# First layer's second pass: two softmax weights loaded as 8 rows and spread by TensorE, the x1 store placed later in SyncE's queue, and a new order

## The chip, the cores and the metric

The kernel runs on one core of a Trainium2 chip. Its time is the device time of one execution in microseconds (us); lower is better. Before the change three runs took 3746.01, 3746.02 and 3751.6 us, median 3746.02. One core has five engines that run beside each other, each with its own queue of instructions: TensorE (PE), VectorE (DVE), ScalarE (ACT), GpSimd (POOL) and SyncE (SP), which here only issues DMAs. They are ordered among each other by semaphores alone.

## The reference, cut to what matters

Four graph layers run over 100,000 nodes of 128 features and 25,000 edges sorted by their target. The first layer is an attention layer with 8 heads of 16 features:

```python
x = x + _L0_gnn_ref(h, edge_attr_64, src, dst, ...)      # h = relu(layernorm(x))
# inside it:
ex = jnp.exp(e - m[dst])
z = jax.ops.segment_sum(ex, dst, num_segments=N)
alpha = ex / z[dst]
msg = v[src] * alpha[:, :, None]
rst = jax.ops.segment_sum(msg, dst, num_segments=N)      # N x 8 x 16
rst = rst.reshape(N, H * D)
rst = rst + h @ Wres.T
```

Since the edges are sorted by target, the segment sum is a running sum along the edges: `agg[e] = keep[e] * agg[e-1] + new[e] * v[e]`. `new` is the edge's weight, and `keep` is zero where a new target begins and rescales the sum where the target stays. Both have one value for each head and edge, 8 rows; the 16 features of a head use the same value.

## The kernel before, in words

The program is a row of stages. Each ends with a barrier of all engines, after which the stage's semaphores are cleared. The stage that the change touches is the second pass of the first layer (lines 1552 to 1679, names that begin with `l0b_` and `l0m_`). Three things run in it side by side:

- **The edges**, 49 groups of 512. SP loads a group's `val` (the values v, 128 features x 512 edges), `keep` and `new` (each as 128 x 512: 8 rows read from DRAM by the DMA 16 times over, `by_head`), `own` and `xe`. DVE multiplies `val` by `new` (L1655) and runs the scan with `keep` (L1659). PE adds the residual (L1632, "RES") and turns the sums back to rows (L1640, L1642, "BACK"). DVE forms x1 (L1669, L1676, "X1"), and SP stores it (L1599, "ST").
- **Half of the nodes**, 49 blocks of 1024, class `NodeNorms` with names `l0m_`: load `x` (L817), statistics (L570, "N_STATS0"), a root in ACT and DVE (L749 to L753, L699 to L705), the norm in ACT (L845), turning and product in PE (L877, L883, L885, L889), the copy of x2 out of PSUM by ACT (L865, "N_X2"), second statistics (L570, L591, L920, L922, "N_STATS2"), second norm in ACT, and two stores (L823, L829).
- **POOL** writes the table `row_map` by 196 indirect DMAs (L1610), waits until they have landed, reads `maps_i` by 196 more (L1615), and waits for those. It waits for none of the other engines inside the stage, and no other engine waits for it until the barrier at the stage's end.

What sets the order is `pipeline`: each engine runs turns, one group a turn, and a table of numbers, `AT`, gives each step its place. The whole part of a number says how many groups behind the turn the step works (AGG=4.465: the group four back), the fraction its place among the engine's steps in the turn. Buffers are four deep (U=4), PSUM banks 0 and 1 belong to the node blocks, 4 to 7 to the edges, and 2 and 3 are free in this stage. The first 12 and the last turns are unrolled, and the 36 groups between run in a loop of nine passes. At SP every step can block all that stands behind it: the store of x1 waits for X1, a load waits until its buffer is free.

Of the kernel before, what the change touches and what calls it, by code (L numbers as in the profile page):

```python
# [19 lines left out]
P = 128  # L20
# [4 lines left out]
EG = EW * P  # L25
U = 4
# [6 lines left out]
ALU = mybir.AluOpType  # L33
# [101 lines left out]
def bass_gnn(nc, a, out):  # L135
# [34 lines left out]
    with ExitStack() as top:  # L170
# [1037 lines left out]
        with Phase(nc) as phase, ExitStack() as ctx:  # L1208
# [3 lines left out]
            def bufs(name, shape, dt=F32):  # L1212
                return [sb(f"l0_{name}{h}", shape, dt, ctx) for h in range(U)]
# [338 lines left out]
        with Phase(nc) as phase, ExitStack() as ctx:  # L1552
# [6 lines left out]
            def sems(name):  # L1559
# [3 lines left out]
            keep = bufs("keep", [P, EG])  # L1563
            new = bufs("new", [P, EG])
# [6 lines left out]
            loaded, loaded_x, stored = (sems(n) for n in ("loaded", "loaded_x", "stored"))  # L1571
# [6 lines left out]
            AT = dict(LOAD=2.531, LOADX=2.734, AGG=4.465, RES=5.713, BACK=6.237, X1=5.738, ST=4.673, N_LOAD=0.758,  # L1578
                      N_STATS0=3.594, N_NORM0=2.153, N_TURN0=6.038, N_RELU0=3.023, N_RES0=6.613, N_X2=3.190, N_ST1=6.622,
                      N_STATS2=6.232, N_NORM2=5.060, N_ST2=7.048, N_GUESS=1.208, N_REFINE=3.878)  # L1580

            @block.sync
            def _(sp):
                def load(i, h):
                    g = i * U + h
                    wait(sp, agg_done, g + 1 - U)
                    sp.dma_start(val[h][:, :], feature_rows(v_e, g)).then_inc(loaded[h], 16)
                    sp.dma_start(keep[h][:, :], by_head(ab_d[0], g)).then_inc(loaded[h], 16)
                    sp.dma_start(new[h][:, :], by_head(ab_d[1], g)).then_inc(loaded[h], 16)
# [36 lines left out]
            def _(pe):  # L1626
# [8 lines left out]

                def back(i, h):
# [9 lines left out]
                pipeline(pe, U, AT, groups, {"RES": residual, "BACK": back} | norms.tensor(pe))  # L1646

            @block.vector
            def _(v):
                norms.roots.clear(v)  # L1650

                def aggregate(i, h):
                    at, g = i * U + h + 1, i * U + h
                    v.wait_ge(loaded[h], 48 * (i + 1))
                    v.tensor_tensor(val[h][:, :], val[h][:, :], new[h][:, :], ALU.mult).then_inc(msg_ready, 1)  # L1655
                    v.wait_ge(msg_ready, at)
                    wait(v, rows_ready, at - U)
                    wait(v, agg_done, g)
                    v.tensor_tensor_scan(agg[h][:, :], keep[h][:, :], val[h][:, :], last_column(agg, h, g), ALU.mult,  # L1659
                                         ALU.add).then_inc(agg_done, 1)  # L1660
# [840 lines left out]
```

## Time and profile before

| | us |
|---|---|
| median of 3 runs | 3746.02 |
| profiled execution, its own time | 3744.62 |
| its span | 3742.9 |
| busy PE / DVE / ACT / POOL over the span | 2776.0 / 3035.9 / 2578.6 / 2487.5 |
| the stage's first instructions | 681.4 |
| the next stage's first instructions | 1273.7 |

The span is the time from the first to the last recorded instruction, the own time lies 1.7 us above it. Busy times are sums over the whole program, and each stage has a limit of its own, so they say little on a change within one stage; for that the rows below are taken from the stage itself. Lines are those of the kernel before (the diff adds ten, so L1659 becomes L1669, and so on).

### The profile page before, as it was taken

The page shows a single profiled execution, that of the slowest core. Times are in us where ns is not written, and L with a number is a line of the kernel's source. Part 1 is how long each engine was busy: PE and PEld are TensorE (multiplying, and loading weights), DVE is VectorE, ACT ScalarE, POOL GpSimd, SP SyncE. Part 2 cuts the span into 40 slices and gives each one's busy share as a digit, 9 for nine tenths or more (in the row PEclk, how much of TensorE's full clock was granted, in tenths as well). Part 3 has the DMA queues.
Part 4 walks back from the last instruction along what each step waited for, and adds up shares of the span by engine and source line. Part 5 has one row for each costly group of instructions (what it writes and reads, how often), then busy time and mean ns, then how long its engine had stood idle before and what let it go on. Part 6 is the DMA issues. An engine that isn't in the chain of part 4 may idle for free. (4 is left out here: it accounts for less than half of the span.)

```text
span 3742.9 us, 59581 instructions
## 1 busy us (share of the span) xinstructions
PE 2776.0 (74%) x15528; PEld 1873.4 (50%) x15528; DVE 3035.9 (81%) x6657; ACT 2578.6 (69%) x5830; POOL 2487.5 (66%) x2371
## 2 busy tenths in 40 slices
PE   3787774467888398889888689999947999899000
PEld 2444442345666266566666545445425777788000
DVE  5999997778999499999999689999967898688400
ACT  3899995567888488788878589999965777333000
POOL 4777772577777677777777377777703444777676
PEclk9999997788889699999999799999977999899555
DMA  4777775699988456666656468888846776899511
GB/s 135 259 257 265 261 260 171 191 238 268 290 292 302 146 188 203 204 203 202 207 198 206 172 219 282 288 286 289 283 159 224 259 266 228 324 392 385 185 44 41
DMA packets 389985, 867.46 MB, mean 232 GB/s; under 512 B 96472, under 2 KB 101242, under 8 KB 389826
## 3 DMA queue, kind: packets, MB, share of 16 engines
q1 hardware_dynamic: 329258, 775.15, 61.0%
q0 software_dynamic: 56448, 88.63, 8.7%
q10 hardware_dynamic: 4152, 2.28, 0.3%
q8 instruction: 44, 0.72, 0.1%
q14 instruction: 83, 0.68, 0.1%
HBM read 487.01 MB, written 381.99 MB: 232 GB/s over the span
## 5 line engine op out<-in xcount | busy, mean ns | idle before, releaser
L642 POOL DMA_INDIRECT l_xin<-t_n,maps_i x392 | 450.5, 1149 | 141.1 <-issue 118.9
L642 POOL DMA_INDIRECT l_xin<-in_x_dram,ends_i x392 | 421.2, 1075 | 161.2 <-issue 155.8
L1610 POOL DMA_INDIRECT row_map<-edge_row,scat_i x196 | 216.4, 1104 | 161.5 <-POOLq L81 94.3
L642 POOL DMA_INDIRECT l_xin<-t_x,maps_i x196 | 238.0, 1214 | 104.5 <-ACT l_nrm L609 58.3
L598 POOL TENSOR_TENSOR l2b_small<-l2b_small,half 128x4 f32<-128x4 f32 x98 | 98.4, 1005 | 307.1 <-DVE l2b_small L586 307.1
L1615 POOL DMA_INDIRECT maps_i<-row_map,ends_i x196 | 226.7, 1157 | 71.5 <-issue 65.6
L2372 POOL DMA_INDIRECT out_dram<-l_res,scat_i x196 | 197.3, 1006 | 81.9 <-issue 61.5
L2363 POOL DMA_INDIRECT l_xin<-t_n,maps_i x196 | 203.0, 1036 | 65.2 <-issue 65.2
L598 POOL TENSOR_TENSOR l1n_small<-l1n_small,half 128x8 f32<-128x8 f32 x98 | 176.8, 1804 | 29.8 <-DVE l1n_small L586 28.5
L845 ACT ACTIVATE l0n_n<-l0n_u,l0n_small 128x128 f32<-128x128 f32 x392 | 156.1, 480 | 33.1 <-DVE l0n_small L705 33.1
L2390 ACT ACTIVATE l_nT<-ps 128x1024 f32<-128x1024 f32 x49 | 50.2, 1025 | 175.8 <-PE ps L2432 167.0
L845 ACT ACTIVATE l0m_n<-l0m_u,l0m_small 128x128 f32<-128x128 f32 x392 | 156.0, 481 | 20.8 <-DVE l0m_small L705 14.7
L1090 POOL TENSOR_TENSOR l1n_u<-l1n_n,g1rows 128x1024 f32<-128x1024 f32 x49 | 115.8, 2364 | 75.2 <-DMA l1n_n<-t_n 75.1
L609 ACT ACTIVATE l_nrm<-l_xin,l_small 128x128 f32<-128x128 f32 x392 | 160.2, 480 | 3.0 <-DVE l_small L705 3.0
L845 ACT ACTIVATE l0n_n<-l0n_x,l0n_small 128x128 f32<-128x128 f32 x392 | 155.6, 482 | 3.7 <-DVE l0n_small L705 3.7
L845 ACT ACTIVATE l0m_n<-l0m_x,l0m_small 128x128 f32<-128x128 f32 x392 | 155.4, 480 | 0.7 <-DVE l0m_small L705 0.7
L1036 ACT ACTIVATE l2n_nh<-l2n_u,l2n_small 128x128 f32<-128x128 f32 x392 | 155.7, 486 | 0.2 <-DVE l2n_small L705 0.2
L1036 ACT ACTIVATE l2n_n<-l2n_x,l2n_small 128x128 f32<-128x128 f32 x392 | 155.4, 478 | 0.0
L570 DVE BATCH_NORM_STATS2 l_st<-l_xin 128x6 f32<-128x256 f32 x392 | 144.2, 420 | 10.6 <-DMA l_xin<-in_x_dram,ends_i 7.2
L1036 ACT ACTIVATE l1n_nh<-l1n_u,l1n_small 128x128 f32<-128x128 f32 x343 | 137.0, 481 | 22.5 <-POOL l1n_small L604 22.5
L1632 PE MATMUL ps<-wres,l0b_own 128*128 128x128 f32 x392 | 64.2, 314 | 117.9 <-DMA l0b_xe<-x_e 117.9
L1036 ACT ACTIVATE l1n_n<-l1n_x,l1n_small 128x128 f32<-128x128 f32 x343 | 136.7, 482 | 0.0
(394 smaller groups left out, 9486.2 us busy)
## 6 DMA issues: line engine op xcount, KB each, us to landing
l0n_x<-in_x_dram SPq DMA_DIRECT2D x49, 512.0 KB, 6.0
hd_e<-l_hT SPq DMA_DIRECT2D x98, 256.0 KB, 4.9
t_x<-l0n_x SPq DMA_DIRECT2D x49, 512.0 KB
t_n<-l0n_n SPq DMA_DIRECT2D x49, 512.0 KB, 3.3
l0m_x<-in_x_dram SPq DMA_DIRECT2D x49, 512.0 KB, 7.3
t_x<-l0m_x SPq DMA_DIRECT2D x49, 512.0 KB
t_n<-l0m_n SPq DMA_DIRECT2D x49, 512.0 KB, 7.2
l1n_n<-t_n SPq DMA_DIRECT2D x49, 512.0 KB
```

What stands on the lines that cost most here:

```text
L570: ins = v.bn_stats(st[:, k, :], src[:, 2 * k:2 * k + 2, :].rearrange("p t c -> p c t"))
L598: g.tensor_tensor(sm[:, RSTD, t], sm[:, VAR, t], half[:, t], ALU.pow).then_inc(link, 1)
L609: ins = act.activation(dst[:, w, :], src[:, w, :], ACT.Identity, scale=sm[:, RSTD, w:w + 1], bias=sm[:, NB, w:w + 1])
L642: g.indirect_dma_start(out=dst[:, w, :], out_offset=None, in_=table, in_offset=bass.IndirectOffsetOnAxis(ap=ends[:, c:c + 1], axis=0), bou ...
L845: ins = act.activation(dst[h % 2][:, t, :], src[h][:, t, :], ACT.Identity, scale=sm[:, RSTD, t:t + 1], bias=sm[:, NB, t:t + 1])
L1036: ins = act.activation(dst[h % 2][:, t, :], src[h][:, t, :], ACT.Identity, scale=sm[:, RSTD, t:t + 1], bias=sm[:, NB, t:t + 1])
L1090: eng.tensor_tensor(self.u[h][:, :, :], self.n2[h % self.n2_depth][:, :, :], wide(g1rows), ALU.mult).then_inc(self.gain_ready, 1)
L1610: g.indirect_dma_start(out=row_map, out_offset=bass.IndirectOffsetOnAxis(ap=scat_i[:, t:t + 1], axis=0), in_=edge_row[:, t:t + 1], in_offs ...
L1615: g.indirect_dma_start(out=smap_i[:, t:t + 1], out_offset=None, in_=row_map, in_offset=bass.IndirectOffsetOnAxis(ap=src_i[:, t:t + 1], axi ...
L1632: ins = pe.matmul(btile(4 + h % 2, w), own[h][:, w * C:(w + 1) * C], wres0[:, :], start=True, stop=True)
L2363: g.indirect_dma_start(out=xin[k % U][:, w, :], out_offset=None, in_=t_n3, in_offset=bass.IndirectOffsetOnAxis(ap=smap_i[:, t:t + 1], axis=0),
L2372: g.indirect_dma_start(out=out, out_offset=bass.IndirectOffsetOnAxis(ap=scat_i[:, t:t + 1], axis=0), in_=res[:, k, w * C:(w + 1) * C], in_ ...
```

## The change

`keep` and `new` are no longer loaded as 128 x 512 each. One DMA (`pair`) brings both as 8 x 2 x 512. A new step of PE, SPREAD, multiplies each half with `head8` (8 x 128, ones where a feature belongs to a head) into PSUM banks 2 and 3, and DVE's multiply and scan read those banks. Banks 2 and 3 exist once, so SPREAD of a group waits for the scan of the group before, and the multiply waits for SPREAD. The table `AT` is new throughout; in it LOAD and LOADX stand at a whole part of 0 and ST at 6, where they stood at 2, 2 and 4.

```diff
-            keep = bufs("keep", [P, EG])
-            new = bufs("new", [P, EG])
+            pair = bufs("pair", [8, 2, EG])
...
-            AT = dict(LOAD=2.531, LOADX=2.734, AGG=4.465, RES=5.713, BACK=6.237, X1=5.738, ST=4.673, N_LOAD=0.758,
+            AT = dict(LOAD=0.585, LOADX=0.826, AGG=4.826, RES=5.915, BACK=6.333, X1=6.298, ST=6.648, N_LOAD=0.326,
...
                     wait(sp, agg_done, g + 1 - U)
                     sp.dma_start(val[h][:, :], feature_rows(v_e, g)).then_inc(loaded[h], 16)
-                    sp.dma_start(keep[h][:, :], by_head(ab_d[0], g)).then_inc(loaded[h], 16)
-                    sp.dma_start(new[h][:, :], by_head(ab_d[1], g)).then_inc(loaded[h], 16)
+                    wait(sp, pair_spread, g + 1 - U)
+                    sp.sem_inc(sp_passed, 1)
+                    sp.dma_start(pair[h][:, :, :], ab_d[:, :, bass.ds(g * EG, EG)].rearrange("t k e -> k t e")
+                                 ).then_inc(loaded_p[h], 16)
...
+                def spread(i, h):
+                    at = i * U + h + 1
+                    pe.wait_ge(loaded_p[h], 16 * (i + 1))
+                    wait(pe, agg_done, at - 1)
+                    pe.matmul(bk(2), head8[:, :], pair[h][:, 0, :], start=True, stop=True)
+                    pe.matmul(bk(3), head8[:, :], pair[h][:, 1, :], start=True, stop=True).then_inc(pair_spread, 1)
...
-                    v.wait_ge(loaded[h], 48 * (i + 1))
-                    v.tensor_tensor(val[h][:, :], val[h][:, :], new[h][:, :], ALU.mult).then_inc(msg_ready, 1)
+                    v.wait_ge(loaded[h], 16 * (i + 1))
+                    v.wait_ge(pair_spread, at)
+                    v.tensor_tensor(val[h][:, :], val[h][:, :], bk(3), ALU.mult).then_inc(msg_ready, 1)
...
-                    v.tensor_tensor_scan(agg[h][:, :], keep[h][:, :], val[h][:, :], last_column(agg, h, g), ALU.mult,
+                    v.tensor_tensor_scan(agg[h][:, :], bk(2), val[h][:, :], last_column(agg, h, g), ALU.mult,
                                          ALU.add).then_inc(agg_done, 1)
```

SyncE's queue, one turn in the unrolled part before the loop, in the kernel before. The digit at a name's end is its buffer, so `l0b_xo3` is the x1 of group 3, modulo 4.

```order
L1587 DMA l0b_val1<-v_e 128x512
L1588 DMA l0b_keep1<-ab_d 128x1x512
L1589 DMA l0b_new1<-ab_d 128x1x512
L823 DMA t_x1<-l0m_x21 128x1024
L1599 DMA t_x1<-l0b_xo3 128x512
```

The same place of the changed kernel, from the load of x to the next one's stores:

```order
L823 DMA t_x1<-l0m_x20 128x1024
L1587 DMA l0b_val2<-v_e 128x512
L1590 DMA l0b_pair2<-ab_d 8x2x512
L1601 DMA t_x1<-l0b_xo0 128x512
L829 DMA t_n2<-l0m_n20 128x1024
L1596 DMA l0b_own2<-hd_e 128x512
L1597 DMA l0b_xe2<-x0_e 128x512
L817 DMA l0m_x03<-in_x_dram 128x1024
```

The store of x1 is now of a group six behind the loads' (before, two behind them), so it finds its value ready, and what blocks the queue in its place is the load of `own` and `xe`, which waits for the x1 whose buffer it takes.

PE in the loop, one turn, before:

```order
L1632 MATMUL ps1<-wres0,l0b_own0 128x128 x4
L87 REGISTER_ALU
L877 MATMUL ps0<-ident,l0m_n00 128x128 x8
L1640 MATMUL ps1<-bias1,ones3 128x512
L1642 MATMUL ps1<-ident,l0b_agg0 128x128 x4
L883 MATMUL ps0<-bias1,ones3 128x512 x2
L885 MATMUL ps0<-wres0,l0m_hT00 128x128 x8
L889 MATMUL ps0<-l0m_x00,ident 128x512 x2
```

and now:

```order
L1642 MATMUL ps0<-l0b_pair0,head8 128x512
L1643 MATMUL ps0<-l0b_pair0,head8 128x512
L87 REGISTER_ALU
L877 MATMUL ps0<-ident,l0m_n01 128x128 x8
L1649 MATMUL ps1<-bias1,ones3 128x512
L1651 MATMUL ps1<-ident,l0b_agg3 128x128 x4
L883 MATMUL ps0<-bias1,ones3 128x512 x2
L885 MATMUL ps0<-wres0,l0m_hT00 128x128 x8
```

The two SPREAD products stand between the residual of the edges and the turning of the next node block (L877). DVE's turn, in the unrolled part, before:

```order
L570 BN_STATS l0m_sx1<-l0m_x21 128x6 x4
L591 SCALAR_TENSOR_TENSOR l0m_small0<-l0m_sx1,eps_sq 128x8
L920 TENSOR_TENSOR l0m_u1<-l0m_x21,l0m_sx1 128x1024
L570 BN_STATS l0m_st0<-l0m_u1 128x6 x4
L922 SCALAR_TENSOR_TENSOR l0m_small0<-l0m_st0,l0m_small0 128x8
L1655 TENSOR_TENSOR l0b_val3<-l0b_val3,l0b_new3 128x512
L1659 SCALAR_TENSOR_TENSOR l0b_agg3<-l0b_keep3,l0b_agg2,l0b_val3 128x512
L570 BN_STATS l0m_st0<-l0m_x00 128x6 x4
L586 SCALAR_TENSOR_TENSOR l0m_small0<-l0m_st0,eps 128x8
L1664 COPY l0b_factor2<-rstd0 128x4
L1669 SCALAR_TENSOR_TENSOR l0b_xe2<-ps1,l0b_factor2,l0b_xe2 128x128 x4
L1676 TENSOR_TENSOR l0b_xo2<-ps1,l0b_xe2 128x512
```

and now:

```order
L702 SCALAR_TENSOR_TENSOR l0m_small3<-l0m_small3 128x16
L705 SCALAR_TENSOR_TENSOR l0m_small3<-l0m_st3,l0m_small3 128x16
L1674 COPY l0b_factor1<-rstd0 128x4
L1679 SCALAR_TENSOR_TENSOR l0b_xe1<-ps1,l0b_factor1,l0b_xe1 128x128 x4
L1686 TENSOR_TENSOR l0b_xo1<-ps1,l0b_xe1 128x512
L570 BN_STATS l0m_sx1<-l0m_x21 128x6 x4
L591 SCALAR_TENSOR_TENSOR l0m_small0<-l0m_sx1,eps_sq 128x8
L920 TENSOR_TENSOR l0m_u1<-l0m_x21,l0m_sx1 128x1024
L570 BN_STATS l0m_st0<-l0m_u1 128x6 x4
L922 SCALAR_TENSOR_TENSOR l0m_small0<-l0m_st0,l0m_small0 128x8
L1665 TENSOR_TENSOR l0b_val3<-l0b_val3,ps0 128x512
L1669 SCALAR_TENSOR_TENSOR l0b_agg3<-ps0,l0b_agg2,l0b_val3 128x512
```

The same instructions stand in both, x1 now ahead of the second statistics, and the multiply and the scan have `ps0` (PSUM) where `new` and `keep` (SBUF) stood.

## Rows read from the trace of the kernel before

**Rows 1.** Windows: us; busy PE, PEld, DVE, ACT, POOL (count); PEclk, DMA share, GB/s

```profile
709.70:751.10 41.40, 32.02 (x191) 21.95 (x189) 39.89 (x110) 32.52 (x77) 32.88 (x29) 1.00 0.88 255
751.10:962.80 211.70, 150.33 (x800) 109.65 (x799) 171.47 (x460) 149.25 (x359) 159.60 (x146) 0.88 0.91 255
962.80:1187.30 224.50, 190.32 (x980) 137.68 (x980) 211.16 (x567) 185.04 (x444) 169.05 (x144) 0.85 0.86 296
1187.30:1228.50 41.20, 34.73 (x199) 23.89 (x199) 39.73 (x109) 34.89 (x84) 32.67 (x29) 0.98 0.84 302
```

**Rows 2.** Timeline at the stage's end: start us, us, engine line op, idle before

```profile
1249.73 0.33 SPq L829 DMA_DIRECT2D t_n<-l0m_n  x1
...
1262.87 0.99 POOL L1615 DMA_INDIRECT maps_i<-row_map,ends_i  x1 [0.30 <-issue]
1273.69 0.34 SPq L996 DMA_DIRECT2D l1n_n<-t_n  x1
```

**Rows 3.** Waits of SyncE's queue, 1240 to 1276 us: total, times, longest

```profile
SPq L1552 <- PEq L1552: 20.1, 1, 20.1
```

**Rows 4.** The two lines of POOL: ns min/median/max, first and last start us

```profile
L1610 POOL DMA_INDIRECT row_map<-edge_row,scat_i x196: 977/982/1967, 682.1 to 964.7; - x196
...
L1615 POOL DMA_INDIRECT maps_i<-row_map,ends_i x196: 992/997/1927, 971.5 to 1262.9; - x196
```

**Rows 5.** The page's groups of these: busy us, mean ns, idle before, releaser

```profile
L1610 POOL DMA_INDIRECT row_map<-edge_row,scat_i x196 | 216.4, 1104 | 161.5 <-POOLq L81 94.3
...
L1615 POOL DMA_INDIRECT maps_i<-row_map,ends_i x196 | 226.7, 1157 | 71.5 <-issue 65.6
```

**Rows 6.** Timeline of POOL and three lines of DVE, 1214 to 1222 us

```profile
1214.94 1.00 POOL L1615 DMA_INDIRECT maps_i<-row_map,ends_i  x1 [0.30 <-issue]
...
1215.42 1.22 DVE L920 TENSOR_TENSOR l0m_u<-l0m_x,l0m_sx 128x1024 f32<-128x1024 f32 x1
...
1216.24 1.27 POOL L1615 DMA_INDIRECT maps_i<-row_map,ends_i  x1 [0.30 <-issue]
...
1217.81 1.00 POOL L1615 DMA_INDIRECT maps_i<-row_map,ends_i  x1 [0.30 <-issue]
...
1218.21 0.69 DVE L1655 TENSOR_TENSOR l0b_val<-l0b_val,l0b_new 128x512 f32<-128x512 f32 x1
1218.93 1.28 DVE L1659 TENSOR_TENSOR_SCAN l0b_agg<-l0b_keep,l0b_agg,l0b_val 128x512 f32<-128x512 f32 x1
1219.12 1.91 POOL L1615 DMA_INDIRECT maps_i<-row_map,ends_i  x1 [0.30 <-issue]
```

**Rows 7.** Timeline of the last layer's stage, POOL beside a scan from PSUM

```profile
3205.10 1.22 DVE L2447 TENSOR_TENSOR_SCAN l_agg<-ps,l_hT 128x512 f32<-128x512 f32 x1 [20.23 <-PE ps L2409]
...
3205.38 1.00 POOL L2363 DMA_INDIRECT l_xin<-t_n,maps_i  x1 [0.30 <-issue]
3206.36 0.69 DVE L2451 TENSOR_TENSOR l_total<-l_agg,l_hT 128x512 f32<-128x512 f32 x1
3206.68 1.24 POOL L2363 DMA_INDIRECT l_xin<-t_n,maps_i  x1 [0.30 <-issue]
```

**Rows 8.** Groups of lines over the span: busy us, mean ns, idle before

```profile
L1659 DVE TENSOR_TENSOR_SCAN l0b_agg<-l0b_keep,l0b_agg,l0b_val 128x512 f32<-128x512 f32 x48 | 61.7, 1286 | 3.2 <-DVE l0b_val L1655 1.8
...
L2447 DVE TENSOR_TENSOR_SCAN l_agg<-ps,l_agg,l_hT 128x512 f32<-128x512 f32 x48 | 61.5, 1282 | 5.6
...
L1676 DVE TENSOR_TENSOR l0b_xo<-ps,l0b_xe 128x512 f32<-128x512 f32 x49 | 33.9, 692 | 6.3 <-DVE l0b_xe L1669 3.5
```

**Rows 9.** Waits in the stage, 660 to 1260 us

```profile
PE ps L1632 <- DMA l0b_xe<-x_e: 117.9, 34, 31.0
...
DVE l0b_val L1655 <- DMA l0b_new<-ab_d: 36.7, 15, 5.8
...
PE ps L877 <- ACT l0m_x L865: 25.6, 25, 2.4
```

**Rows 10.** Timeline of PE, late in the stage, at the full clock

```profile
1226.14 1.88 PE L889 MATMUL ps<-l0m_x,ident 128*128 128x512 f32 x4
```

**Rows 11.** DMA issues, 751 to 962 us: count, KB each, median us to landing

```profile
l0m_x<-in_x_dram SPq DMA_DIRECT2D x17, 512.0 KB, 12.5
...
l0b_keep<-ab_d SPq DMA_DIRECT2D x17, 256.0 KB
l0b_new<-ab_d SPq DMA_DIRECT2D x17, 256.0 KB
```

More of the change, by code:

```diff
@@ L1570, in bass_gnn @@
             factor = bufs("factor", [P, EW])
-            loaded, loaded_x, stored = (sems(n) for n in ("loaded", "loaded_x", "stored"))
+            loaded, loaded_p, loaded_x, stored = (sems(n) for n in ("loaded", "loaded_p", "loaded_x", "stored"))
+            pair_spread, sp_passed = sem("pair_spread"), sem("sp_passed")
             map_put, map_got = sem("map_put"), sem("map_got")
@@ L1576, in bass_gnn @@
             block = ctx.enter_context(nc.Block())
-            AT = dict(LOAD=2.531, LOADX=2.734, AGG=4.465, RES=5.713, BACK=6.237, X1=5.738, ST=4.673, N_LOAD=0.758,
-                      N_STATS0=3.594, N_NORM0=2.153, N_TURN0=6.038, N_RELU0=3.023, N_RES0=6.613, N_X2=3.190, N_ST1=6.622,
-                      N_STATS2=6.232, N_NORM2=5.060, N_ST2=7.048, N_GUESS=1.208, N_REFINE=3.878)
+            AT = dict(LOAD=0.585, LOADX=0.826, AGG=4.826, RES=5.915, BACK=6.333, X1=6.298, ST=6.648, N_LOAD=0.326,
+                      N_STATS0=3.218, N_NORM0=1.247, N_TURN0=6.224, N_RELU0=2.230, N_RES0=6.421, N_X2=2.960, N_ST1=6.504,
+                      N_STATS2=6.527, N_NORM2=4.130, N_ST2=6.767, N_GUESS=0.758, N_REFINE=4.279, SPREAD=4.940)
             @block.sync
@@ L1644, in back @@
                     ins.then_inc(rows_ready, 1)
-                pipeline(pe, U, AT, groups, {"RES": residual, "BACK": back} | norms.tensor(pe))
+                pipeline(pe, U, AT, groups, {"SPREAD": spread, "RES": residual, "BACK": back} | norms.tensor(pe))
             @block.vector
```

## The prediction

> **What bounds the kernel now.** I looked first at where the stage stands and what ends it. In the timeline around its end the last DMA issue of the node blocks is at 1249.73, POOL's last gather ends at 1262.87 + 0.99 = 1263.86, and the next stage starts at 1273.69 [rows 2]. SyncE stood at the barrier for 20.1 us [rows 3], so it had come there at about 1253.5. The stage therefore ends by POOL, whose chain runs from 682.1 to 1263.9, 581.7 us, and 9.8 us more until its last DMA has landed and the barrier is passed. The other engines are done 20 us earlier. A gain of theirs alone moves nothing.
>
> So the first question is what sets POOL's time. The two lines of POOL show a median near their minimum (982 and 997 ns) and a maximum of twice that [rows 4]; the means are 1104 and 1157 ns [rows 5]. The excess is 196 x (1.104 - 0.982) = 23.9 us plus 196 x (1.157 - 0.997) = 31.4 us: 55 us of waiting inside the issues. The timeline shows beside what: an issue that starts during L920 takes 1.27 us, one during the scan L1659 takes 1.91 us, one during neither takes 1.00 [rows 6]. I counted this over the stage, by which instruction of DVE was running 0.1 us after an issue's start: 42 issues in the scan averaged 1.72 us (30 us of excess; the last is at 1229.41 and takes 1.91), 47 in L920 averaged 1.48 (22.5 us), all the others 0.99. L1655, also with two SBUF operands, was met by five issues only, which averaged 1.31.
>
> The second question is what the other engines do when POOL is quicker. Rows 1 cut the steady part at starts of L1655: the windows hold 4, 17, 21 and 4 groups, so 10.35, 12.45, 10.69 and 10.3 us a group. DVE is busy for 96% of the first and last, 94% of the third and only 81% of the second [rows 1]. In the second the DMA share is 0.91 [rows 1] and the x loads take 12.5 us to land [rows 11]; there DVE's waits for the load of `new` belong, 36.7 us in all, and most of PE's 117.9 us for `xe` [rows 9] (31.0 of them are its wait from the stage before).
>
> **The change part by part.**
>
> *POOL's stretched issues.* After the change the multiply and the scan have one operand in PSUM. The last layer has such a scan, L2447: an issue of POOL that starts 0.28 us into it takes 1.00 us, while the next one, inside a multiply of two SBUF tiles, takes 1.24 [rows 7]. Of these scans 46 met an issue, from 3205.38 to 3449.64, and the mean is 0.998 us; 47 met inside L1669 (PSUM operand) average 0.99. So the scan's 30 us go, and the 1.6 at L1655. What L920 will then cost changes with the rhythm, since POOL's starts are no longer set by the scan. From its release by one L920, POOL issues every 1.30 us (1.00 + 0.30 [rows 6]); eight issues are 10.4 us. With groups of 10.69 us in the loop, the issue at 10.4 falls into the next L920 with 0.3 us of it to run. With groups of 10.35 it drifts through, and the mean is half of 1.22, 0.6 us. 36 x 0.3 + 13 x 0.6 = 19 us. Bounds: 0 (never met) and 49 x 0.61 = 30 (always met, at random). The 22.5 of now lies between. I take 19: POOL's chain is 581.7 - 55 + 19 = 546 us, 36 shorter. Its last issue ends at 1228, the next stage starts at 1238. Bounds: 25 and 55 us shorter.
>
> The Trainium skill, page "SBUF — State Buffer", section "Who interferes with whom", says that a DVE instruction with two SBUF inputs contends with a GpSimd instruction that reads SBUF, and one with at most one SBUF input does not; by this the sum is the one above. The same section infers that descriptor generation needs only the write interface, which such a `tensor_tensor` leaves free. By that inference POOL's stretch would not come from where the operands lie, and nothing of the 30 us would go; the measured 1.72 beside 0.998 us speaks against it.
>
> *DMA traffic.* A group now moves 512 KB for x, 2 x 512 for the node stores, 5 x 256 for the edge loads and 256 for x1: 3072 KB. `keep` and `new`, 512 KB [rows 11], become 32 KB: 84.4% is left. 12.45 x 0.91 = 11.3 us of DMA time a group in the slow window becomes 9.6, below DVE's 10.35 to 10.7. So the DMA wait at L1655 goes, and what is late next is DVE itself. With ten unrolled groups at 10.35 and 36 in the loop at 10.69 the 46 groups take 488 us instead of 518.8 [rows 1]: 30 us earlier, 3 of them lost at the start, since two more statistics now wait for x loads queued behind `own` and `xe`. SyncE reaches the barrier at about 1226, next stage at 1227. That is below POOL's 1238, and it caps the gain at 46 us.
>
> *DVE's own work.* The multiply and scan keep their cost: 1282 ns for a scan from PSUM beside 1286, and 692 ns for a multiply with a PSUM operand beside 690 [rows 6, 8]. The count of instructions is the same. Zero.
>
> *PE.* SPREAD is two products of 512 columns in fp32. L889 is the same form with 128 rows, 1.88 us at the full clock [rows 10], so 49 x 1.88 = 92 us of new work. PE has 34.73 us busy in four groups of the last window, 8.7 a group; with SPREAD 10.6 summed, less what adjacent products overlap, about 10. This fits into DVE's 10.35 with almost nothing left. It takes the place of waits: 25.6 us for x2 and the DMA waits for `xe` [rows 9], since SPREAD stands right ahead of L877, where PE waits. Queued behind SPREAD are L877 and so ACT's copy and the next norm; SPREAD's own wait, for the scan before, is met 8 us earlier in DVE's turn. I take zero, with 0 to 0.6 us a group as bounds.
>
> *SyncE.* The x1 store no longer blocks; `own` and `xe` are asked for almost four groups ahead of RES, two before. The load of x still waits for the x2 four blocks back, but the statistics that need it now follow that block's second statistics by only L570, L920, L570, the multiply and the scan, about 6.5 us, 9 from x2 itself; before, a whole turn more. A landing of 12.5 us as in rows 11 would be late by 3; with 16% less in the queue I expect 6 to 8 and no wait. `sem_inc` is one instruction without data, zero.
>
> **Sum.** The profiled execution took 3744.62 us; 36 off gives 3708.6. The median of runs is 1.4 higher: 3710.
>
> **Rivals.**
> A, *PE or the x load paces the groups.* For it: the loop's granted clock was 0.85 although PE was busy 85% of it [rows 1], and PE's work at that share is 10 / 0.85 = 11.7 us a group; or an x load late by 1 us in the first 25 groups. Against: PE's pauses are what SPREAD fills, and the clock was 1.00 in the window with the steadiest pace. At 11.2 us in the loop's 36 groups the node side ends 36 x 0.5 = 18 us later, next stage at 1246: 28 us gained, 3718. The late x loads make it 25 us, 3725. At 11.7 it is 36 us, next stage at 1264: 10 gained, 3736. The skill's page "TensorE: Matmul & The Clock Gate", section "Part 1: The HAM clock gate (the "warmup" mystery)", says that sustained work opens the clock to full speed; by it this rival fades as SPREAD fills the pauses.
> B, *slower: PE at the low clock.* At a granted share of 0.75, below every window of rows 1, the 10 us of PE become 13.3 a group, 46 x 13.3 = 612 instead of 519 us: 93 later for the node side, less its 20 of slack: 73 slower, 3819. It decides from a share of 0.84 downward in all groups (11.9 us each, 547 us, node side at 1282).
> C, *POOL does not speed up*, the stretch being something else: 0 to 5 us gained, 3741 to 3746.
> D, *more than the cap*, through shorter landings of POOL's DMAs (the 9.8 us at the end and the one wait between its two lines): 3690 to 3698.
>
> **Chances.** Forecast, 3698 to 3721: 0.70. A: 0.16, of which 0.04 within 0.2% (7.5 us, which is about what a measurement of this kernel can tell from none). B: 0.03. C: 0.06, all within 0.2%. D: 0.05. Faster 0.87, same 0.10, slower 0.03. Range for 8 in 10: 3697 to 3730; the forecast's own is 3698 to 3721.
>
> **What would show it.** The changed kernel's stage should last 556 us instead of 592; POOL's means 1.00 to 1.08 us with no issue of 1.9 us beside the scan; no DVE wait at the multiply for a DMA; windows of 10.3 to 10.7 us a group throughout, a DMA share near 0.75 and a PE clock above 0.9. POOL should still end last, by about 10 us. If SyncE's wait at the barrier is near zero instead, PE or the x load paced the groups (A). If POOL's issues beside the scan still last 1.7 us, C holds, and the whole account falls.

## The result and the profile after

The changed kernel takes 3720.15 us (median of 4 runs, 3715.43 to 3724.78) against 3748.81 for the kernel before, run beside it: a ratio of 0.9928, 95% interval 0.9911 to 0.9945. That is 27 us less by the ratio, 29 by the medians. A second set on another chip gave 3721.88 us and 0.992 (0.9896 to 0.9943). The profiled execution took 3718.22 us, its span is 3716.5.

The forecast was 3710.0, 36 us less. The stage did shrink by those 36 us, but it does not end as forecast, and some 11 us are lost in the stage behind it. The timeline of SyncE's queue in the changed kernel, at the stage's end (start us, us, engine line op):

```profile
1227.83 0.36 SPq L823 DMA_DIRECT2D t_x<-l0m_x  x1
1228.24 0.78 SPq L1601 DMA_DIRECT2D t_x<-l0b_xo  x1
1233.48 0.33 SPq L829 DMA_DIRECT2D t_n<-l0m_n  x1
1237.58 0.34 SPq L996 DMA_DIRECT2D l1n_n<-t_n  x1
```

L996 opens the next stage at 1237.58; before, this row stood at 1273.69 [rows 2]. The forecast was 1238. But GpSimd's last gather is long done by then, as its timeline shows:

```profile
1216.69 1.00 POOL L1617 DMA_INDIRECT maps_i<-row_map,ends_i  x1 [0.30 <-issue]
1218.00 1.00 POOL L1617 DMA_INDIRECT maps_i<-row_map,ends_i  x1 [0.30 <-issue]
```

It ends at 1219.0 (forecast 1228), and with the 10 us until its DMA has landed the barrier could have opened at 1229. SyncE brings its last store only at 1233.5, and its waits at the barrier (in total, times, longest) have gone from 20.1 us [rows 3] to

```profile
SPq L1552 <- PEq L1552: 0.2, 1, 0.2
```

The end now belongs to the node side. The page's groups of the two GpSimd lines answer to rows 5:

```profile
L1612 POOL DMA_INDIRECT row_map<-edge_row,scat_i x196 | 200.4, 1022 | 162.3 <-POOLq L81 95.9
L1617 POOL DMA_INDIRECT maps_i<-row_map,ends_i x196 | 199.7, 1019 | 69.6 <-issue 64.9
```

443.1 us have become 400.1. An issue that starts during a scan of VectorE now takes 0.989 us (mean of 46 that met one; 1.72 before). What is left, 12 us, stands beside L920: 37 met, 1.32 us each.

Windows of the changed kernel (us; busy PE, PEld, DVE, ACT, POOL; PEclk, DMA share, GB/s), first the whole stage, then, cut at two starts of the multiply, 19 groups and the next 20:

```profile
681.00:1237.60 556.60, 492.14 (x2499) 322.09 (x2499) 497.56 (x1340) 429.99 (x1040) 400.06 (x392) 0.93 0.75 235
757.90:968.10 210.20, 190.27 (x984) 125.84 (x983) 192.57 (x514) 166.90 (x404) 153.48 (x150) 0.96 0.89 245
968.10:1179.70 211.60, 195.28 (x1022) 127.86 (x1022) 201.03 (x541) 174.41 (x421) 158.55 (x157) 0.98 0.72 253
```

That is 11.06 and 10.58 us a group. The slow stretch of 12.45 us a group [rows 1] has lost most of its excess, but it is not gone; it still ends about when GpSimd's scatters do (the last ends at 949.8; before, at 965.7). VectorE waits nowhere for a load at the multiply. In the first of the two windows ScalarE waits for the store of `t_n` to free its buffer, in the second it does not, and the stores of `t_x` land later in the first (count, KB, median us to landing; 19 and 20 of them, one for each group):

```profile
ACT l0m_n L845 <- DMA t_n<-l0m_n: 20.0, 13, 3.4
t_x<-l0m_x SPq DMA_DIRECT2D x19, 512.0 KB, 7.7
t_x<-l0m_x SPq DMA_DIRECT2D x20, 512.0 KB, 5.2
```

What the engines wait for otherwise (in total, times, longest, over the stage):

```profile
ACT l0m_x L865 <- PE ps L889: 58.7, 49, 4.0
PE ps L883 <- ACT l0m_hT L853: 41.5, 33, 3.5
SPq L817 <- ACT l0m_x L865: 246.1, 44, 18.2
```

The last row sets a reading of the queue right that was made before the run: behind the freed store of x1 it is not the load of `own` and `xe` that blocks SyncE, since no wait is recorded there, but the load of x, which waits for ScalarE's copy of x2.

ScalarE waits for TensorE in every group. One turn of TensorE's timeline shows why:

```profile
1100.32 1.09 PE L877 MATMUL ps<-ident,l0m_n 128*128 128x128 f32 x8
1101.35 0.39 PE L1649 MATMUL ps<-bias,ones 3*128 3x512 bf16 x1
1101.67 1.16 PE L1651 MATMUL ps<-ident,l0b_agg 128*128 128x128 f32 x8
1103.68 0.60 PE L883 MATMUL ps<-bias,ones 3*128 3x512 bf16 x2 [0.85 <-ACT l0m_hT L853]
1104.21 2.05 PE L885 MATMUL ps<-wres,l0m_hT 128*128 128x128 f32 x16
1106.10 1.88 PE L889 MATMUL ps<-l0m_x,ident 128*128 128x512 f32 x4
1107.82 1.05 PE L1634 MATMUL ps<-wres,l0b_own 128*128 128x128 f32 x8
1108.80 1.12 PE L1642 MATMUL ps<-l0b_pair,head 8*128 8x512 f32 x2
1109.76 1.02 PE L1643 MATMUL ps<-l0b_pair,head 8*128 8x512 f32 x2
1110.71 1.09 PE L877 MATMUL ps<-ident,l0m_n 128*128 128x128 f32 x8
```

From one L877 to the next are 10.39 us, and TensorE stands still for 0.85 of them. The spread takes 1.98 us (1108.80 to 1110.78).

### The profile page after: what moved, and what is told of

Its sections match the earlier page's. It is cut to its first block and busy times, and to the rows that moved or that the text cites. A ratio compares the mean times of both kernels' runs of the same rounds, so it can differ in the third digit from the quotient of the medians.

```text
span 3716.5 us, 59989 instructions
## 1 busy us (share of the span) xinstructions
PE 2846.8 (77%) x15724; PEld 1894.0 (51%) x15724; DVE 3041.6 (82%) x6657; ACT 2574.6 (69%) x5830; POOL 2421.8 (65%) x2371
## 5 line engine op out<-in xcount | busy, mean ns | idle before, releaser
L642 POOL DMA_INDIRECT l_xin<-t_n,maps_i x392 | 446.8, 1140 | 141.2 <-issue 119.2
L642 POOL DMA_INDIRECT l_xin<-in_x_dram,ends_i x392 | 419.8, 1071 | 161.9 <-issue 155.8
L642 POOL DMA_INDIRECT l_xin<-t_x,maps_i x196 | 236.3, 1206 | 138.3 <-ACT l_nrm L609 92.2
L1612 POOL DMA_INDIRECT row_map<-edge_row,scat_i x196 | 200.4, 1022 | 162.3 <-POOLq L81 95.9
L1617 POOL DMA_INDIRECT maps_i<-row_map,ends_i x196 | 199.7, 1019 | 69.6 <-issue 64.9
L845 ACT ACTIVATE l0m_n<-l0m_u,l0m_small 128x128 f32<-128x128 f32 x392 | 156.0, 481 | 41.1 <-DMA t_n<-l0m_n 22.4
L609 ACT ACTIVATE l_nrm<-l_xin,l_small 128x128 f32<-128x128 f32 x392 | 160.2, 480 | 3.0 <-DVE l_small L705 3.0
L570 DVE BATCH_NORM_STATS2 l_st<-l_xin 128x6 f32<-128x256 f32 x392 | 144.2, 420 | 10.8 <-DMA l_xin<-in_x_dram,ends_i 7.3
L1036 ACT ACTIVATE l1n_nh<-l1n_u,l1n_small 128x128 f32<-128x128 f32 x343 | 137.0, 480 | 22.5 <-POOL l1n_small L604 22.5
L1107 PEld LDWEIGHTS ps<-wsi,l1n_hTh 128*128 128x128 f32 x784 | 119.0, 240 | 23.3 <-issue 23.3
```

The source lines that it names most:

```text
L570: ins = v.bn_stats(st[:, k, :], src[:, 2 * k:2 * k + 2, :].rearrange("p t c -> p c t"))
L609: ins = act.activation(dst[:, w, :], src[:, w, :], ACT.Identity, scale=sm[:, RSTD, w:w + 1], bias=sm[:, NB, w:w + 1])
L642: g.indirect_dma_start(out=dst[:, w, :], out_offset=None, in_=table, in_offset=bass.IndirectOffsetOnAxis(ap=ends[:, c:c + 1], axis=0), bou ...
L845: ins = act.activation(dst[h % 2][:, t, :], src[h][:, t, :], ACT.Identity, scale=sm[:, RSTD, t:t + 1], bias=sm[:, NB, t:t + 1])
L1036: ins = act.activation(dst[h % 2][:, t, :], src[h][:, t, :], ACT.Identity, scale=sm[:, RSTD, t:t + 1], bias=sm[:, NB, t:t + 1])
L1107: ins = pe.matmul(btile(bank + t // 4, t % 4), hT[h % len(hT)][:, t, :], weight[:, :], start=False, stop=t % 4 == 3)
```

## The experiments

The times are medians, the ratios those to the kernel before, run beside each. "Stage" is the changed stage and "next" the one behind it, each from the table load of ScalarE that opens it to the following one, in the profiled execution. The stage starts between 680 and 684 us in every kernel here.

| kernel | us | ratio, 95% | stage | next |
|---|---|---|---|---|
| before | 3748.81 | | 592.3 | 868.1 |
| changed | 3720.15 | 0.9928 (0.9911, 0.9945) | 555.4 | 879.3 |
| changed, again | 3721.88 | 0.992 (0.9896, 0.9943) | 556.5 | 878.8 |
| changed, operands in SBUF | 3753.69 | 1.0012 (1.0, 1.0025) | 591.9 | 880.0 |
| changed, old loads kept | 3793.5 | 1.0124 (1.0104, 1.0144) | 631.5 | 880.5 |
| before, half the scatters | 3705.48 | 0.9884 (0.9867, 0.9902) | 558.0 | 867.4 |
| changed, half the scatters | 3710.25 | 0.9892 (0.987, 0.9913) | 550.3 | 880.6 |
| new path, old order | 3770.25 | 1.0062 (1.0038, 1.0085) | 615.0 | 877.5 |
| old path, new order | 3804.94 | 1.0152 (1.0129, 1.0175) | 637.5 | 876.0 |
| changed, SyncE's numbers back | 4220.03 | 1.1262 (1.1229, 1.1294) | 1061.1 | 875.4 |
| new path, old order, SyncE's numbers new | 3717.41 | 0.9912 (0.9884, 0.994) | 557.0 | 874.6 |
| keep by TensorE, new by DMA | 3751.69 | 1.0004 (0.9988, 1.0021) | 578.7 | 875.1 |
| changed, TensorE warmed | 3724.34 | 0.9941 (0.9921, 0.9961) | 567.1 | 874.5 |
| before, TensorE warmed | 3747.69 | 0.9997 (0.9985, 1.0009) | 586.6 | 865.8 |

**Where the operands lie.**

```diff
+                v.memset(keep[:, :], 0.5)
+                v.memset(new[:, :], 0.5).then_inc(filled, 1)
...
-                    v.tensor_tensor(val[h][:, :], val[h][:, :], bk(3), ALU.mult).then_inc(msg_ready, 1)
+                    v.tensor_tensor(val[h][:, :], val[h][:, :], new[:, :], ALU.mult).then_inc(msg_ready, 1)
...
-                    v.tensor_tensor_scan(agg[h][:, :], bk(2), val[h][:, :], ...
+                    v.tensor_tensor_scan(agg[h][:, :], keep[:, :], val[h][:, :], ...
```

> The changed kernel, with all its loads, matmuls and its order, but VectorE's multiply and its scan read constant tiles in SBUF (filled once with 0.5) instead of banks 3 and 2 of PSUM; the weights are thereby left out of the result. It separates where the operands lie from the traffic that is gone. Theory (two SBUF operands on VectorE stretch GpSimd's issues that start beside them): the two GpSimd lines go back from 200 us each to 215 to 225 us, the excess beside the scan comes back (mean 1.6 to 1.8 us for an issue that starts beside it, instead of 0.99), GpSimd's last issue ends 25 to 40 us later than in the changed kernel, it is again the last to end, and the whole runs 3735 to 3745 us. Rival (GpSimd was relieved because less is transferred): the lines stay at 200 us and the whole stays within 3 us of the changed kernel, 3717 to 3723 us.

3753.69 us: all of the gain is gone, which is more than the theory's 3735 to 3745. The two lines of GpSimd are busy 224.1 and 221.9 us (the windows' sum is 446), and its timeline beside VectorE's scan, now L1674, shows the old stretch:

```profile
1190.04 1.00 POOL L1619 DMA_INDIRECT maps_i<-row_map,ends_i  x1 [0.30 <-issue]
1191.34 1.00 POOL L1619 DMA_INDIRECT maps_i<-row_map,ends_i  x1 [0.30 <-issue]
1191.82 1.22 DVE L920 TENSOR_TENSOR l0m_u<-l0m_x,l0m_sx 128x1024 f32<-128x1024 f32 x1
1192.65 1.25 POOL L1619 DMA_INDIRECT maps_i<-row_map,ends_i  x1 [0.31 <-issue]
1194.21 1.00 POOL L1619 DMA_INDIRECT maps_i<-row_map,ends_i  x1 [0.30 <-issue]
1194.62 0.69 DVE L1670 TENSOR_TENSOR l0b_val<-l0b_val,l0b_new 128x512 f32<-128x512 f32 x1
1195.34 1.28 DVE L1674 TENSOR_TENSOR_SCAN l0b_agg<-l0b_keep,l0b_agg,l0b_val 128x512 f32<-128x512 f32 x1
1195.51 1.92 POOL L1619 DMA_INDIRECT maps_i<-row_map,ends_i  x1 [0.30 <-issue]
1197.73 0.99 POOL L1619 DMA_INDIRECT maps_i<-row_map,ends_i  x1 [0.30 <-issue]
```

The issue at 1195.51, 0.17 us into the scan, takes 1.92 us and ends 0.8 us behind it (1197.43 against 1196.62), as if most of its own work had waited for the scan's end; in the changed kernel an issue 0.32 us into the same scan takes 1.00:

```profile
1190.87 1.28 DVE L1669 TENSOR_TENSOR_SCAN l0b_agg<-ps,l0b_agg,l0b_val 128x512 f32<-128x512 f32 x1
1191.19 1.00 POOL L1617 DMA_INDIRECT maps_i<-row_map,ends_i  x1 [0.30 <-issue]
```

GpSimd's last issue starts at 1264.06 instead of 1218.00, 46 us later where 25 to 40 were expected, and SyncE waits at the barrier again:

```profile
SPq L1552 <- PEq L1552: 33.0, 1, 33.0
```

The traffic is as light as in the changed kernel, the order and TensorE's work are the same. So GpSimd's relief comes from the operands' place alone. The Trainium skill, page "SBUF — State Buffer", section "Who interferes with whom", says that a VectorE instruction with at most one SBUF input, outside its two-port modes, does not contend with GpSimd; these rows agree (1.00 beside 1.92 us). It infers that descriptor generation is not held up by a `tensor_tensor` with two; the issues of an indirect DMA are, by these rows. Whether by the reading of the index or by the writing of descriptors, no run here separates.

**The traffic.**

```diff
+                    sp.dma_start(keep[h][:, :], by_head(ab_d[0], g)).then_inc(loaded[h], 16)
+                    sp.dma_start(new[h][:, :], by_head(ab_d[1], g)).then_inc(loaded[h], 16)
...
-                    v.wait_ge(loaded[h], 16 * (i + 1))
+                    v.wait_ge(loaded[h], 48 * (i + 1))
```

> The changed kernel, but the two broadcasts from DRAM of before (keep and new, 256 KB each and group) are still made, into tiles that nobody reads; the multiply waits for them as before. Operands come from PSUM. It separates the traffic from the operands. Theory (the groups' pace went with the traffic, GpSimd's time with the operands): GpSimd's two lines stay near 200 us each, but DMA's share goes back to 0.83 to 0.90, the groups take 11.2 to 11.8 us each instead of 10.76, VectorE waits again for a load at the multiply, and the node side ends the stage 20 to 45 us later: the whole 3735 to 3760 us, so no faster than before. Rival (the traffic was covered all along, TensorE's work sets the pace): 3717 to 3725 us.

3793.5 us, slower than either theory. GpSimd is as quick as in the changed kernel (198.6 and 204.1 us), the node side ends 76 us later. The expected sign did not come: VectorE does not wait for a load at the multiply but for the load of x (26.7 us in 12 waits; 6.3 in the changed kernel), and the DMA share is 0.79, not 0.83 to 0.90. In this order the lighter traffic is a condition, not a bonus.

**GpSimd's own share.** In both kernels, half of the row map is left out:

```diff
-                for t in range(T):
+                for t in range(T // 2):
                     g.indirect_dma_start(out=row_map, ...
```

> The kernel before, with only 98 of the 196 scatters of the row map on GpSimd (half of the map is left out, about 100 us of GpSimd's work in the stage). Theory (GpSimd ended the stage, 20.1 us behind the stores that SyncE's barrier had waited with): the stage ends with the node side's last store, some 18 to 22 us earlier, about 3724 to 3730 us. Rival (GpSimd's end and the node side's are tied together by the DMA engines): over 30 us faster, since the scatters' transfers go too. Second rival: no faster than 5 us, if the node side was last.

3705.48 us, 44 less than before, 34 of them in the stage; I had expected about 22, the first rival over 30. The wait of 20.1 us at the barrier is gone (0.2), and the node side itself ends its stage 14 us earlier than SyncE had reached the barrier before (1239.2 against 1253.6). So GpSimd's scatters did more to the old kernel than end its stage: they also slowed the node side. The starts of the multiply say where. In groups and us a group, from the seventh group to the last scatter's end and from there to the 46th group:

| kernel | last scatter ends | beside the scatters | behind them |
|---|---|---|---|
| before | 965.7 | 18 at 12.37 | 21 at 10.66 |
| before, half the scatters | 818.2 | 6 at 12.75 | 33 at 10.63 |
| changed | 949.8 | 18 at 11.08 | 21 at 10.59 |
| changed, half the scatters | 811.9 | 5 at 11.46 | 34 at 10.58 |

The slow stretch ends with the scatters, in both kernels, and behind them all four run at one pace. In the kernel before the DMA engines were busier in the slow stretch and moved less (share 0.91 at 255 GB/s, then 0.86 at 296 [rows 1]). Whether it is the scatters' transfers or something on the way to them, these runs don't separate.

> The changed kernel, with only 98 of the 196 scatters of the row map on GpSimd (half of the map is left out). Theory (after the change GpSimd is done 18 us ahead of the node side, so it no longer ends the stage): within 4 us of the changed kernel, 3714 to 3722 us. Rival (GpSimd's issues still hold the node side up through the DMA queues or SBUF): 8 to 20 us faster, 3700 to 3712 us.

3710.25 us. The stage is 5 us shorter, less than the rival's 8 and more than the theory's nothing, and the whole 10, but its interval (0.987 to 0.9913) touches that of the changed kernel (0.9911 to 0.9945). Some 5 to 13 us still hang on GpSimd's scatters there (5 in the stage, 13 by the two ratios), against 44 before.

**The order alone, and the path alone.** The first takes the changed kernel and puts the old table back (with SPREAD=4.750), the second takes the kernel before with the new table.

```diff
-            AT = dict(LOAD=0.585, LOADX=0.826, AGG=4.826, RES=5.915, BACK=6.333, X1=6.298, ST=6.648, ...
+            AT = dict(LOAD=2.531, LOADX=2.734, AGG=4.465, RES=5.713, BACK=6.237, X1=5.738, ST=4.673, ...
```

> The changed kernel's data path (8 rows spread by TensorE, operands in PSUM), but the order numbers of before, with SPREAD put in at 4.750. It undoes the order alone. Theory (the gain came with the operands' place, which relieves GpSimd; the new order is worth little): GpSimd's two lines at 200 us each, the stage within 6 us of the changed kernel's 556 us, the whole 3716 to 3726 us. Rival (with 92 us more of TensorE's work the old order doesn't fit: TensorE waits for VectorE's scan ahead of every spread): the stage 565 to 585 us, the whole 3730 to 3748 us.

> The kernel before (two broadcasts of 256 KB from DRAM, operands in SBUF) with the new order numbers alone. Theory (the new order was found for the lighter traffic and holds stores back): the stage ends by the node side, 600 to 632 us after its start, as where the broadcasts were kept beside the new path (631.5 us), and the whole is 3752 to 3792 us, slower than before. Rival (the order carries the gain): the whole 3715 to 3730 us. Beside it: the next stage took 868 us in the two kernels with the old path and 880 us in the four with the new path or the new order; if its 12 us hang on the path's instructions this run shows 868 us there, if on the order 880 us.

3770.25 and 3804.94 us: each half alone makes the kernel slower, by 21 and 56 us, and both together make it 29 faster. I had held the order for worth 5 us; that theory fell. The waits of the new path with the old order (in total, times, longest) name the place:

```profile
ACT l0m_hT L853 <- PE ps L877: 128.9, 48, 8.1
PE ps L1643 <- DMA l0b_pair<-ab_d: 59.2, 18, 25.6
```

and SyncE's queue in it says why the 8 rows come late:

```profile
906.29 0.81 SPq L1591 DMA_DIRECT2D l0b_pair<-ab_d  x1
907.36 0.36 SPq L823 DMA_DIRECT2D t_x<-l0m_x  x1
915.75 0.35 SPq L1602 DMA_DIRECT2D t_x<-l0b_xo  x1
916.20 0.38 SPq L1597 DMA_DIRECT2D l0b_own<-hd_e  x1
916.77 0.35 SPq L1598 DMA_DIRECT2D l0b_xe<-x_e  x1
917.33 0.33 SPq L817 DMA_DIRECT2D l0m_x<-in_x_dram  x1
917.76 0.38 SPq L829 DMA_DIRECT2D t_n<-l0m_n  x1
918.40 0.33 SPq L1588 DMA_DIRECT2D l0b_val<-v_e  x1
918.99 0.59 SPq L1591 DMA_DIRECT2D l0b_pair<-ab_d  x1
```

SyncE issues nothing from 907.7 to 915.75: it stands at L1602, the store of x1 (328.7 us in 49 waits), and behind it stands every load of the next group. The kernel before waits there too, 265 us in 49 waits, but its weights are needed only by the multiply; now TensorE needs them for the spread, which stands ahead of L877.

**Three numbers of the order.**

```diff
-            AT = dict(LOAD=0.585, LOADX=0.826, ... ST=6.648, ...
+            AT = dict(LOAD=2.585, LOADX=2.826, ... ST=4.648, ...
```

> The changed kernel with three of its order numbers put back near where they were: LOAD=2.585 and LOADX=2.826 (the loads two groups later in SyncE's queue) and ST=4.648 (the store of x1 two groups earlier, so that the queue stands at it). Path and all other numbers as changed. Old order and new path together took 3770 us and TensorE waited 59 us for the load of the 8 rows. Theory (what the new order gives is the queue: loads go out ahead of a store that is still waited for): the stage 590 to 615 us instead of 556, SyncE waits over 200 us at the store of x1, TensorE over 30 us for the pair's load, the whole 3750 to 3770 us. Rival (the gain is in the order of the compute engines): within 4 us of the changed kernel, 3716 to 3724 us.

> The other half: the new path with the order of before everywhere but for the three numbers of SyncE's queue (LOAD=0.585, LOADX=0.826, ST=6.648). Theory of the queue: the loads no longer stand behind the store, TensorE's wait for the pair's load (59 us with the old order) goes below 10 us, the stage 555 to 575 us, the whole 3718 to 3738 us. Rival (compute engines' order): as the old order, 3760 to 3775 us.

The first takes 4220.03 us, far beyond either theory: TensorE waits in nearly every group for the pair, with the multiply behind it.

```profile
ACT l0m_hT L853 <- PE ps L877: 436.6, 46, 11.7
PE ps L1642 <- DMA l0b_pair<-ab_d: 342.8, 46, 27.3
DVE l0b_val L1665 <- PE ps L1643: 285.7, 47, 8.0
```

I had expected SyncE to stand at the store of x1. It stands at the load of x instead (L817, 752.1 us), which waits for ScalarE's copy of TensorE's product (L865). The edge loads stand close behind it, as in the changed kernel (which waits there for 246 us), but they are now for a group two nearer to its use. So TensorE waits for a pair whose load waits for TensorE: a stage of 1061 us, 21.7 a group. The mechanism (a load behind an instruction that waits) is the one named, the instruction is another, and the size was missed by 450 us.

The second is the old order in everything but these three numbers. It takes 3717.41 us, as fast as the changed kernel. The wait of TensorE for the pair has shrunk to a single one of 22.5 us, ahead of the first groups (23.7 in the changed kernel). So with the new path, three of the twenty numbers that both tables have, the places of the edge loads and of the x1 store in SyncE's queue, carry what the order gives; with these three in place the other seventeen are worth nothing that can be measured. With the three old they are not neutral: the old seventeen give 3770 us, the new ones 4220. Whether it is the earlier loads or the later store, these two runs don't separate.

**Half of the spread.** Only `keep` goes through TensorE; `new` is broadcast from DRAM as before.

```diff
+                    sp.dma_start(new[h][:, :], by_head(ab_d[1], g)).then_inc(loaded[h], 16)
...
-                    pe.matmul(bk(2), head8[:, :], pair[h][:, 0, :], start=True, stop=True)
-                    pe.matmul(bk(3), head8[:, :], pair[h][:, 1, :], start=True, stop=True).then_inc(pair_spread, 1)
+                    pe.matmul(bk(2), head8[:, :], pair[h][:, :], start=True, stop=True).then_inc(pair_spread, 1)
...
-                    v.tensor_tensor(val[h][:, :], val[h][:, :], bk(3), ALU.mult).then_inc(msg_ready, 1)
+                    v.tensor_tensor(val[h][:, :], val[h][:, :], new[h][:, :], ALU.mult).then_inc(msg_ready, 1)
```

> The changed kernel with only one of the two weights spread by TensorE: keep comes as 8 rows through PSUM (the scan reads it there), new comes by the broadcast of 256 KB from DRAM as before and the multiply reads it in SBUF. Order as changed. TensorE has 46 us less work than in the changed kernel (about 446 us busy instead of 492), the DMA engines 256 KB per group more. In the trace of before the multiply stretched GpSimd's issues by 1.6 us in all, the scan by 30 us. Theory of a balance between TensorE and the DMA engines: GpSimd's lines stay at 200 to 203 us each, the node side paces, and as both broadcasts kept cost 74 us, one costs up to half of it less what TensorE's relief gives: the stage 560 to 590 us, the whole 3724 to 3752 us. Rival (TensorE's work is the whole limit of the new stage): 3700 to 3715 us, faster than both kernels.

3751.69 us, stage 578.7, at the slow end of the theory for the whole (the profiled execution was one of the quicker of twelve, 3741.18 us). GpSimd stays quick (399.16 us busy in the stage): the scan's operand is what counts for it. But 256 KB more a group cost 23 us of the stage in spite of less work for TensorE.

```profile
PE ps L883 <- ACT l0m_hT L853: 86.4, 47, 4.8
ACT l0m_x L865 <- PE ps L889: 78.3, 49, 4.1
ACT l0m_n L845 <- DMA t_n<-l0m_n: 44.1, 23, 4.0
```

The last row is new in size (22.4 us in the changed kernel): ScalarE waits until the store of `t_n` has freed its buffer.

**The stage behind.** In the changed kernel it takes 11 us more, though no instruction of it was moved. In the profile its first products ran at 1.2 GHz for longer (L1818 2.07 us for two; 1.12 before).

```diff
+                for _ in range(27):
+                    pe.matmul(bk(6)[:, 0:3 * C], ident[:, :], wqkv[:, :, :].rearrange("p k c -> p (k c)"), start=True,
+                              stop=True)
                 pipeline(pe, U, AT, groups, {"TURN": turn_rows, "XW": products, "BACK": back} | outs.tensor(pe))
```

> The changed kernel with 27 matmuls of 128x384 into an unused bank at the start of the next stage, where TensorE is idle for its first 21 us. Their result is not read. Theory (the next stage loses its 12 us because its first group's matmuls run at 1.2 GHz; the late start of the first groups is never made up): that group's L1818 and L1819 take 1.1 us instead of 2.07, the stage 868 to 872 us instead of 880, the whole 3709 to 3714 us. Rival (the 12 us come from somewhere else, a slower pace of all groups or loads): the first matmuls quicker, the stage still 877 to 882 us, the whole 3717 to 3723 us.

> The kernel before with the same 27 matmuls at the start of the next stage. Theory: its first group ran at 2.4 GHz from some 3.5 us after its first matmul as it was, so the stage stays at 866 to 869 us and the whole is within 3 us of before. Rival (the clock's rise falls at another moment with each kernel and even the lucky one gains by work ahead of it): the stage 860 to 865 us, the whole 4 to 8 us faster than before.

The matmuls do what they should. TensorE's timeline of the first:

```profile
1249.70 20.22 PE L1830 MATMUL ps<-wqkv,ident 128*128 128x384 f32 x54 [14.38 <-PEq L81]
1270.84 0.28 PE L1812 MATMUL ps<-ident,l_attr 128*16 128x128 f32 x1 [0.92 <-ACT l_nrm L609]
```

```profile
1273.04 1.12 PE L1818 MATMUL ps<-l_attrT,edge_w 16*128 16x512 f32 x2 [0.28 <-ACT l_hT L1785]
```

L1818 comes 23.3 us behind the stage's opening (24.8 in the changed kernel, 24.7 before), yet the stage takes 874.5 us, not 868 to 872, and the whole is not faster (3724.34 and 3720.15 are the same within their intervals). The warmed kernel before behaves as the theory had it.

> The changed kernel unaltered, on the chip of the runs beside it. It shows how much its stages vary from one profiled execution to the next: the kernel with matmuls put ahead of the next stage had the same code up to there and took 567 us for the stage instead of 556. Theory (the stage's length is a chance of some 10 us in each execution): the stage lies between 550 and 570 us, the stage after it again 876 to 881 us, the whole 3715 to 3730 us. Rival (the stage is fixed at 555 to 557 us and the other kernel's 567 us was its own).

The repeat speaks against the clock. This time the opening had the full clock of its own accord (granted 0.75 and 1.00 in the ten-microsecond windows from 20 us on, where the first profile had 0.50 and 0.70), and still the stage takes 878.8 us. The changed stage itself took 556.5, which fits theory and rival alike. Where the warmed kernel's 567.1 come from can be seen: up to there it has the same code, its groups beside the scatters took 11.71 us each (11.08 and 11.12 in the two profiles of the changed kernel), and behind the scatters 10.60 in it and the repeat, 10.59 in the first. The warmed kernel before took 11.51 beside the scatters where the other profile has 12.37. So in profiles of the same code it is the stretch beside the scatters that varies.

What costs the next stage 6 to 13 us stays open. It is 866 to 868 us in the three kernels with the old path and old order and 874 to 881 in all others, one of which (old path, new order) has that stage instruction for instruction as before. The wait that grows is GpSimd's at L642 for ScalarE's L609, 58.3 us before, 71.7 with the new order alone, 96.6 in the repeat. The clock at its opening is excluded as the whole cause, by the repeat (878.8) and by the warmed kernel (874.5); what the stage inherits from the stage before was not found.

## Why the prediction was right, and where it was not

**What bounds the kernel: incomplete.** GpSimd did end the stage. But the reading that all others are "done 20 us earlier" took the node side for independent of it. With half of the scatters away it ended 14 us earlier. And the sign that was named for the forecast, GpSimd last by about 10 us, did not come: it was done some 9 us ahead of the node side, its last DMA landed.

**GpSimd's stretched issues: right in mechanism, sized within its bounds.** The scan's 30 us went, as forecast, and only for the operands' place. L920 cost some 12 us instead of 19, the idle times between the issues fell by nearly 3, and GpSimd's chain became 46 us shorter, not 36 (bounds 25 to 55).

**DMA traffic and node side: the term that missed.** Forecast were 10.35 us a group in the unrolled part and 10.69 in the loop, 488 for the 46, next stage possible at 1227. It took 494.8 and 1237.6, so the cap on the gain was 36 us and not 46. Of these 10.6 us, 2 came before the first of the 46 groups (714.5; forecast about 712.7), 7 in them and 2 behind them. The 7 lie in the 19 groups beside the scatters, 11.06 us each, where "what is late next is DVE itself" had them at 10.69; the other 27 groups cancel out. The wait for `new` went as forecast, but the slow stretch did not go with it: there ScalarE waited 20.0 us for the stores of `t_n`, and VectorE for ScalarE (6.8 us, in the waits at L699 and L570). Node side and GpSimd changed places, and the two errors, 9 us early and nearly 11 us late, met at the forecast 1238. The right time of the stage is in part luck.

**TensorE's spread priced at zero: right where nothing else disturbs.** Behind the scatters a group takes 10.59 us with the spread and took 10.66 without it. TensorE's turn of 10.39 us has 0.85 of standstill, and ScalarE waits for it 58.7 us over the stage, but VectorE is busy 95% of the second window. Beside the scatters no run takes the spread away alone, so a share of it in the 11.06 us is neither shown nor excluded. The SyncE wait of 0.2 us is the sign that was named for rival A, a pace set by TensorE or by late x loads. Its 11.2 us in all of the loop did not come, and the x loads were late in three groups only.

**SyncE: the place was right, the price was not seen.** I wrote that the store no longer blocks and booked nothing for it. With the old table as a whole the same change is 21 us slower than before, and putting its three numbers of the edge loads and the x1 store to the new values makes it 53 us faster. What took the store's place as SyncE's wait is the load of x, 246 us, not `own` and `xe`. That x's load would not be waited for held nearly (6.3 us in three waits of VectorE; it landed in 5.2 us, forecast 6 to 8).

**The sum: 36 forecast, 27 measured.** The missing part is in no step: I took the rest of the kernel as unchanged, and the next stage grew by 11 us. The range of 3697 to 3730 held this; the forecast's own, to 3721, held the first set and just missed the second (3721.88).

B (slower by a low clock) did not happen: the granted clock rose from 0.86 to 0.93 over the stage. C is refuted by the 0.989 us beside the scan. D (more than the cap) did not come: the stage gained 36 us and no more.

## To carry to other kernels

Where GpSimd issues indirect DMAs beside VectorE, look at the durations of single issues against their minimum, and move one of two SBUF operands of the VectorE instruction to PSUM; here, taking that step back alone cost 36 us of stage time. When a value changes from being used late to being used early (by a matmul ahead of the queue), move its load in the issuing queue at the same time: data path and queue places were each a loss alone. When the engine that ends a stage is relieved, work out the next one with its new work in it, waits between engines included, not only its sum of busy time. And when a stage has a slow stretch, look for the work of another engine that begins or ends with it: here it was the scatters.

## What the runs showed that I had not expected

- Path and order, alone 21 and 56 us slower, were 29 us faster together; three numbers in an order table moved the changed kernel from 3720 to 4220 us.
- Half of 196 scatter issues took 44 us off the kernel before, but only about 10 off the changed one; the slow groups of the stage end when the scatters do.
- A stage whose program is the same instruction for instruction took 868 us behind one order of the preceding stage and 876 behind another; in that pair the clock at the opening differed too, but the changed kernel's repeat took 879 with an opening like the 868's.
